# A cross-attention kernel: the last value projection split between the first scores

### What does this kernel compute?

```python
qh = _split_heads(layer_norm(q, ln_q_g, ln_q_b) @ w_q.T)
kh = _split_heads(layer_norm(k, ln_k_g, ln_k_b) @ w_k.T)
vh = _split_heads(layer_norm(v, ln_v_g, ln_v_b) @ w_v.T)
scores = jnp.einsum('bhqp,bhkp->bhqk', qh, kh) / jnp.sqrt(jnp.float32(P_S))
attn = jax.nn.softmax(scores, axis=-1)
ctx = jnp.einsum('bhqk,bhkp->bhqp', attn, vh)
ctx = ctx.transpose(0, 2, 1, 3).reshape(b, q_l, H_S)
return q + ctx @ w_fc.T + b_fc
```

### What does the change do?

The first two scores are issued ahead of `first_unit`, and the last value projection, `values(3, 1)`, is issued in two halves of four matmuls, one behind each of them. It stood before between the last two pairs of maximum products, which now follow each other. The three `warm_up` products are gone. The wait for the last copy of projected values, which `warm_up` held, is now ahead of the first `values_product`. ScalarE copies the second half of the last values after exponential 1 in place of before exponential 0. In the first unit, the banks of scores 0 to 9, of maximum 7 and of the transposed maxima are other ones.

```diff
--- before.py
+++ after.py
@@ -40,10 +40,10 @@
 ALL = TILES * UNITS * B
 LEAD = 2 * TILES
 WOVEN = UNITS * B - LEAD // TILES
-SCORE_BANK = ((3, 6, 0, 3, 2, 4, 3, 2, 3, 4, 6, 6, 3, 4, 3, 0),
+SCORE_BANK = ((6, 0, 3, 2, 4, 3, 2, 4, 2, 3, 6, 6, 3, 4, 3, 0),
               (2, 6, 3, 2, 6, 0, 6, 0, 5, 1, 5, 6, 4, 2, 5, 6),
               (6, 2, 1, 2, 6, 1, 3, 2, 5, 0, 5, 4, 6, 5, 4, 6))
-MAX_BANK = ((5, 1, 0, 6, 5, 0, 1, 2, 5, 0, 1, 2, 6, 5, 1, 4),
+MAX_BANK = ((5, 1, 0, 6, 5, 0, 1, 4, 5, 0, 1, 2, 6, 5, 1, 4),
             (5, 0, 1, 4, 5, 2, 1, 4, 3, 2, 0, 3, 1, 0, 3, 4),
             (4, 5, 0, 3, 5, 4, 6, 1, 4, 1, 2, 3, 0, 2, 1, 3))
 MAX_PLACE = ((0, 8, 1, 9, 2, 3, 10, 11, 12, 4, 13, 5, 14, 6, 15, 7),
@@ -52,7 +52,7 @@
 MAX_GROUP = (((0, 1), (1, 2), (3, 2), (5, 2), (7, 1), (8, 1), (9, 2), (11, 1), (12, 2), (14, 1), (15, 1)),
              ((0, 1), (1, 2), (3, 1), (4, 1), (5, 2), (7, 2), (9, 1), (10, 1), (11, 1), (12, 2), (14, 1), (15, 1)),
              ((0, 2), (2, 1), (3, 1), (4, 2), (6, 1), (7, 1), (8, 1), (9, 2), (11, 1), (12, 1), (13, 2), (15, 1)))
-ROWS_BANK = (4, 6, 6)
+ROWS_BANK = (3, 6, 6)
 ROWS_AT = (8, 9, 9, 8)
 FIRST_OUT = 8
 WOVEN_OUTS = WOVEN - FIRST_OUT
@@ -598,11 +598,12 @@
             max_rows(0, mt_first)
             first_parts(B - 1, (2, 3))
             values(B - 1, 0)
-            values(B - 1, 1)
             for m in range(ALL):
                 u, q = m // TILES, m // G
                 if m % TILES == rows_at(u) and u + 1 < UNITS * B:
                     max_rows(u + 1, mt_ps[rows_bank(u + 1)])
+                if m == 2:
+                    values(B - 1, 1)
                 act.wait_ge(s_st, m + 1)
                 if m % G == 0 and q >= 4:
                     act.wait_ge(s_pv, q - 3)
@@ -806,15 +807,17 @@
                 if own[-1] == FT - 1:
                     r.then_inc(s_prj, 1)
 
-            def values(b, k):
-                pe.wait_ge(s_tev, 6 * b + 6)
-                wait_first(pe, ("v", b, k))
-                for h in range(2):
+            def values(b, k, own=(0, 1)):
+                if own[0] == 0:
+                    pe.wait_ge(s_tev, 6 * b + 6)
+                    wait_first(pe, ("v", b, k))
+                for h in own:
                     for f in range(FT):
                         r = nc.tensor.matmul(bank[BANK["v", b, k]][:, bass.ts(h, DM)],
                                              lnT[:, 2, f, bass.ts(2 * k + h, P)], w_sb["v"][:, f, :],
                                              start=(f == 0), stop=(f == FT - 1))
-                r.then_inc(s_vprj, 1)
+                if own[-1] == 1:
+                    r.then_inc(s_vprj, 1)
 
             def max_tile(n):
 
@@ -872,6 +875,8 @@
                         pe.wait_ge(s_turn, u - UNITS * LAST)
                     elif u:
                         pe.wait_ge(s_oev, u)
+                    else:
+                        pe.wait_ge(s_vev, 2 * B)
                 pe.wait_ge(s_exp, G * (q + 1))
                 for j in range(G):
                     last = nc.tensor.matmul(pv_ps[32 * j:32 * j + 32, :], v_st[:, g, t, j, :], probs[:, q % 4, j, :],
@@ -898,10 +903,6 @@
                                                 w_last[:, half, :], start=(half == 0), stop=(half == 1))
                 last.then_inc(s_fc, 1)
 
-            def warm_up():
-                pe.wait_ge(s_vev, 2 * B)
-                nc.tensor.matmul(pv_ps, heat[:, 0:P], heat[:, :], start=True, stop=True)
-
             def first_unit():
 
                 u = 0
@@ -912,12 +913,7 @@
                 def maximum(k):
                     max_tile(LEAD + k)
 
-                score(0)
-                warm_up()
-                score(1)
-                warm_up()
                 score(2)
-                warm_up()
                 maximum(0)
                 score(3)
                 score(4)
@@ -1114,10 +1110,14 @@
             max_two(13)
             values(3, 0)
             max_two(14)
-            values(3, 1)
             max_two(15)
+            pe.wait_ge(s_rest, 4 * B - 1)
+            score_tile(0)
+            values(3, 1, (0,))
+            pe.wait_ge(s_rest, 4 * B)
+            score_tile(1)
+            values(3, 1, (1,))
             pe.wait_ge(s_vones, 1)
-            pe.wait_ge(s_rest, 4 * B)
             pe.wait_ge(s_vev, 2 * B - 1)
             first_unit()
             for u in range(1, FIRST_OUT):
```

### What did one profiled run look like?

One profiled execution on the slowest core, in us unless ns is written; L12 is line 12 of the kernel. 1 busy time (PEld: TensorE's weight loads), 2 busy tenths in 40 slices (PEclk: granted clock), 3 DMA queues, 4 the chain that ended last, 5 costly groups with the idle time before them and its releaser, 6 DMA issues.

```text
span 243.8 us, 4162 instructions
## 1 busy us (share of the span) xinstructions
PE 235.3 (97%) x1319; PEld 108.8 (45%) x1319; DVE 204.0 (84%) x346; ACT 178.3 (73%) x351; POOL 49.8 (20%) x111
## 2 busy tenths in 40 slices
PE   7999999899998999999999998999999999999985
PEld 2458473463543444343444343434434344433344
DVE  4899896997759999999999998998999999890243
ACT  2376646257367889898898986989898898979630
POOL 2000000011020202206013335521526323062000
PEclk9999999999999999999999999999999999999999
DMA  6988599484580427325253455733437361033104
GB/s 167 341 180 332 159 308 360 177 269 115 198 211 4 131 81 206 113 93 152 88 158 100 113 154 134 194 93 110 122 91 198 114 172 26 9 89 133 44 0 172
DMA packets 26219, 36.02 MB, mean 148 GB/s; under 512 B 4390, under 2 KB 12838, under 8 KB 26198
## 3 DMA queue, kind: packets, MB, share of 16 engines
q1 hardware_dynamic: 26198, 35.77, 49.6%
HBM read 21.53 MB, written 13.73 MB: 145 GB/s over the span
## 4 chain that ended last, share of the span: by engine, by line
PE 76%; DVE 9%; DMA 5%; SPq 4%; ACT 2%; issue 1%; ACTq 0%; DVEq 0%
PE ps L877 26%; PE ps L862 18%; PE ps L835 18%; PE ps L894 5%; SPq L322 3%; PE ps L804 3%; DMA q_rows<-parts 3%; PE ps L814 2%; DVE xn L654 2%; DVE stats L627 2%; DVE parts L662 1%; PE ps L897 1%; DVE neg_max L670 1%; ACT probs L609 1%; DMA k_rows<-parts 1%
## 5 line engine op out<-in xcount | busy, mean ns | idle before, releaser
L609 ACT ACTIVATE probs<-ps 128x512 f32<-128x512 f32 x256 | 134.7, 603 | 21.9 <-PE ps L862 20.8
L684 DVE TENSOR_REDUCE neg_max<-ps 128x1 f32<-128x512 f32 (+1 forms) x167 | 134.2, 864 | 9.2 <-PE ps L835 7.1
L835 PE MATMUL ps<-ks,qs 48*128 48x512 f32 x256 | 75.9, 451 | 2.5 <-DVE neg_max L684 1.5
L862 PE MATMUL ps<-qs,ks 51*128 51x512 f32 x256 | 71.1, 432 | 0.1
L877 PE MATMUL ps<-probs,v_st 128*32 128x512 f32 x512 | 68.2, 604 | 1.2 <-ACT probs L609 0.9
L835 PEld LDWEIGHTS ps<-ks,qs 48*128 48x128 f32 x256 | 34.4, 184 | 46.5 <-ACT probs L609 15.8
L862 PEld LDWEIGHTS ps<-qs,ks 51*128 51x128 f32 x256 | 35.4, 184 | 19.8 <-ACT probs L609 12.6
L461 POOL TENSOR_TENSOR m_parts<-neg_max,zeros 128x16 bf16<-128x16 f32 x16 | 3.5, 221 | 159.9 <-DVE neg_max L684 85.6
L670 DVE TENSOR_REDUCE neg_max<-ps 128x2 f32<-128x1024 f32 x16 | 19.3, 1217 | 4.8 <-PE ps L835 4.8
L538 ACT ACTIVATE lnT<-ps,lnc 128x512 f32<-128x512 f32 x24 | 16.9, 775 | 7.3 <-PE ps L793 7.3
L877 PEld LDWEIGHTS ps<-probs,v_st 128*32 128x32 f32 x512 | 10.2, 108 | 22.8 <-issue 19.5
(11 more groups left out here) (54 smaller groups left out, 145.5 us busy)
## 6 DMA issues: line engine op xcount, KB each, us to landing
q_rows<-parts SPq DMA_DIRECT2D x8, 512.0 KB, 3.8
k_rows<-parts SPq DMA_DIRECT2D x8, 512.0 KB, 3.3
qs<-q_rows SPq DMA_DIRECT2D x32, 128.0 KB, 2.7
ks<-k_rows SPq DMA_DIRECT2D x32, 128.0 KB, 3.0
unit_out<-o_sb SPq DMA_DIRECT2D x12, 256.0 KB, 2.7
cin<-context SPq DMA_DIRECT2D x4, 512.0 KB, 6.9
qs<-q_rows SPq DMA_DIRECT2D x32, 64.0 KB, 2.6
ks<-k_rows SPq DMA_DIRECT2D x32, 64.0 KB, 3.0
```

What stands on the lines that cost most here:

```text
L609: nc.scalar.activation(probs[:, q % 4, m % G, :], bank[score_bank(m)], ACT.Exp, scale=SCALE)\
L684: nc.vector.tensor_reduce(dst, src, AX.X, ALU.max, negate=True).then_inc(s_red, 1)
L835: r = nc.tensor.matmul(bank[max_bank(n)], qs[own, g, c, bass.ts(t, P)], ks[own, g, c, :], start=True, stop=True)
L862: nc.tensor.matmul(bank[score_bank(m)], ks[own, g, j // 2, bass.ts(t, P)], qs[own, g, j // 2, :], start=True, stop=True).then_inc(s_st, 1)
```

### How long did it take before?

| what | before |
| --- | --- |
| device time, median of 3 runs (range) | 246.03 us (245.02 to 246.13) |
| time of the profiled execution | 245.69 us |
| its span in the profile | 243.8 us |
| TensorE matmuls busy | 235.3 us (97%) |
| VectorE busy | 204.0 us (84%) |
| ScalarE busy | 178.3 us (73%) |
| GpSimd busy | 49.8 us (20%) |
| granted TensorE clock, mean | 1.00 of full speed |

### What did the forecast say?

The prediction took TensorE to set the pace where the change acts. It summed 246.03 - 1.03 (three products out) + 0.1 (score 5's wait) = 245.1 us, with a range of 243.9 to 246.7 us.

### Did it help?

The kernel needs nearly the same time, 0.41% less.

The changed kernel takes 244.52 us (median of 13 runs, 243.49 to 245.51), the kernel before 245.54 us (13 runs, 244.51 to 246.84). The ratio is 0.9959, with a 95% interval of 0.9940 to 0.9978: faster by 0.41%, 1.0 us.

What follows compares the result with a forecast made beforehand.

Steps and rivals of the forecast that it cites:

- The products give 1.03 us: Before the first unit's maximum 0: taking out three products of zeros shortens TensorE's chain by 0.39 + 0.32 + 0.32 = 1.03 us.
- The projection "adds nothing", and the pairs of maxima only move: Last value projection keeps eight matmuls, adding nothing; the pair of maxima moves up 1.9 us, which VectorE can take.
- About 0.1 us is lost before score 5: In the first unit, score 5 now waits for exponential 2, behind ScalarE's copy of the last values: 0.1 us lost.
- The shift carries to the end: Behind maximum 0, TensorE is busy 9.96 of 10 us and VectorE 9.68, so the roughly 1.0 us shift should reach the end.
- The renamed banks mostly keep each product's earlier reader: Renamed banks: each product mostly keeps its earlier reader; only score 5 does not, estimated to lose 0.1 us.
- Score 0 might wait for the row maxima: Score 0, wanted near 66.9 us, needs row maxima whose DMA is issued at 62.14 to 63.66; their landing time was unknown.
- the way named as the strongest to a slower kernel: Rows land just before 68.44 us, score 0 idles TensorE 1.5 us: about 246.8 us; slower by over 0.5% given 0.13.

### Why was the prediction right, and what it left out?

The prediction said 245.1 us from 246.03, a gain of 0.9 us within half a per cent. Measured were 244.52 us against 245.54, a gain of 1.0 us (ratio 0.9959, interval 0.9940 to 0.9978).

The main cause is the one it named: three products of zeros stood on TensorE's path in front of the first unit, and the change takes them off it. The measure is the stage from the start of the pair of maxima behind the projection values(3, 0) to the first transposition, which took 7.14 us before and 6.17 after, each in one profile. Three runs show the cause. With the three gathered at a place where TensorE waits anyway, in the old order and with the old banks, the kernel gained just as much time (ratio 0.9959, 0.9937 to 0.9980), though its stage took 6.44 us. With three put back into the changed kernel 0.66 us of the 0.97 us of its stage were lost again. And with twelve instead of three the stage grew by 1.94 us, nine times 0.216, and the kernel took 248.07 us against 245.59.

Point by point:

- **The products give 1.03 us.** Good in sum, but not all of it is theirs, and it isn't what they cost. The products taken out alone shorten the stage by 0.71 us, and the new order with its banks alone by 0.31. With the products out and nothing else moved, the three scores, now next to each other, took 0.63 us where scores and products together had taken 2.24, so 1.61 us of TensorE came free; but 0.95 of it came back as a wait for VectorE's reduction. In the changed kernel the halves of the projection stand between the scores and fill that time with work.
- **The projection "adds nothing", and the pairs of maxima only move.** This is the step that was off, on both sides. By the starts in TensorE's timeline the eight matmuls took 68.33 - 66.40 = 1.93 us before and, in two halves, 1.06 + 1.06 after, so 0.19 more. The two pairs next to each other with score 0 behind them take 67.45 - 66.55 = 0.90 us, where they took 0.43 + 0.34 + 0.42 = 1.19 before: 0.29 less. Score 2 takes 0.34 in place of 0.43. With three times 0.32 for the products this gives the whole gain up to maximum 0: 0.96 + 0.29 + 0.09 - 0.19 = 1.15 us. VectorE did take the earlier pair: it reduced the two pairs on end, from 67.09 to 69.45 us, and was idle before maximum 0.
- **About 0.1 us is lost before score 5.** Right in its mechanism: score 5 waited for exponential 2, behind the copy of the last values. The wait was 0.29 us; maximum 0 started 1.15 us earlier by the stage and the transposition 0.97, so 0.18 us were lost and not 0.1. That the sum came out so close is partly luck, since this miss and the one above nearly cancel.
- **The shift carries to the end.** It did: from the transposition to TensorE's last group of products it is 164.39 us before and 164.42 after, and the time fell by 1.0 us where the stage fell by 0.97.
- **The renamed banks mostly keep each product's earlier reader.** Only score 5 was given a price, but the banks mattered more for score 0. With the old banks in the new order score 0 waited 1.18 us for the reduction of the pair of maxima just ahead of it, and the gain was gone.
- **Score 0 might wait for the row maxima.** It did not. Its weights loaded at 66.89 us, straight behind the maxima, so the way named as the strongest to a slower kernel did not exist.
- **What was missing: the clock.** The prediction noted that nothing reads those products and took them for pure cost. With them out and nothing in their place TensorE stood idle 0.95 us in the profile, the granted clock fell from full to 0.50 (2.4 to 1.2 GHz) about 2.5 us later, and six of twelve runs had a lowered mean clock: those at full clock took 244.2 to 244.7 us, those at 0.979 took 247.3 to 248.5, and the ratio came to 0.9996 (0.9958 to 1.0034). With the same order and the three products in the gap the clock was lowered in one of twelve, on another chip. With the value projection in one piece TensorE idled 1.19 us and the clock was lowered in eight of twelve, median 247.36 us. The changed kernel held a mean of 0.999 or more in all 13 runs. The strongest rival should thus have been this: real work in the place of the zeros that leaves a gap of about a microsecond, for about 3 us more. The Trainium skill's page "TensorE: Matmul & The Clock Gate", section "Part 1: The HAM clock gate", says that the default is the throttled state and that activity releases it, at one of two clocks. On the two clocks the traces agree: stretches at 1.00 and at 0.50, and values between only where a stretch spans a change.

So the change consists of parts that bring the time (the products out) and parts that keep it. The halves of the projection fill TensorE between the scores; in one piece they cost 0.29 us at full clock and the clock besides. The renamed banks have to go with the new order: with the old ones the whole gain was gone (ratio 1.0009, 0.9986 to 1.0032, with ten of twelve runs at full clock). By the time alone the new order wins nothing over the simplest repair: the changed kernel took 244.52 us, and the kernel before with its three products moved into the wait 244.53; the 0.27 us between their stages (6.17 and 6.44) doesn't show in the times.

Open is which gaps lower the clock and which do not. The changed kernel has a wait of 1.44 us that ends at 46.6 us, in the prologue, and keeps full clock. That it is idle time at this place is argued and not shown: it rests on filling the gap, with the mean clock lowered in one of twelve runs with the zeros in it and in six of twelve without, on two chips. On the chip of the first of these the kernel before had none of 23 lowered, and on that of the second two of 29.

The executions at full clock with the zeros out, in the old order, took about 244.4 us, 1.1 us less than the kernel before, where the stage shows 0.71. Times of one kernel scatter by more than that, and the profiles show one source: the wait of TensorE near 46 us in the prologue ran from none to 1.44 us over the eight profiles. It lies ahead of the change, and its length went with when the stage began, at 64.98 to 66.55 us.

### What carries over to other kernels?

A product that nothing reads may stand there for the clock. Before it is taken out, ask what fills its place: it is free where the engine waits anyway and costs its full length where the engine sets the pace, more still if it keeps apart products that would run faster next to each other, as the scores here. Real work in its place made the stage shortest here (6.17 us against 6.44), but only in the form that left TensorE a wait of 0.29 us; the one that left 1.19 us had a lowered clock in eight of twelve runs. Look at the granted clock of every single run and not at the median alone, since a fall that comes in half of the runs shows up as two groups of times.

To judge a change of 1 us in 245, compare a landmark inside the trace and not the spans: here the spans differed by 0.4 us and the landmark by 0.97, as the profiled execution had come 0.58 us late to the place. Then check that the shift arrives: behind the landmark the two profiles agree to 0.03 us.

### What did the runs show of the hardware?

- In three profiles the clock fell behind gaps of TensorE of 0.95, 1.18 and 1.19 us at this place, between 0.7 and 2.5 us after the gap had ended, when TensorE was busy again without a pause. It then stayed low for some 3 us in one profile and for over 9 us in two others, and a mean clock of 0.979 over the execution went with about 3 us more time. From the transposition to TensorE's last group of products the five profiles at full clock took 164.4 us, the one with the short fall 165.7, and the two with the long one 167.7.
- The same gap did not always do it: six of twelve executions of one program kept the full clock, and ten of twelve of another with a gap of 1.18 us in its profile.
- Products of zeros of 128 x 512 in bf16 took 0.216 us each back to back, 0.21 each behind a half of the projection, and about 0.32 us of the chain each when they stood alone between scores.
- Three scores (51 of the 128 rows each) took 0.63 us next to each other, and 0.42 or 0.43 us each with a product of zeros between them.
